# Second attention with its scores as float32r halves of 64 rows, two heads in the two halves of TensorE's rows

**Trace summary.** How to read it: one execution, slowest core, us unless ns; L and a number is a source line. 1 busy time by engine, 2 the same in 40 slices (tenths; PEclk the granted TensorE clock), 3 DMA queues, 4 the chain that set the end, 5 groups by cost and what they waited for, 6 DMA issues and landing times. The chain is left out here.

```text
span 1470.7 us, 25382 instructions
## 1 busy us (share of the span) xinstructions
PE 1337.8 (91%) x7972; PEld 612.8 (42%) x7972; DVE 969.7 (66%) x1769; ACT 879.0 (60%) x2377; POOL 172.0 (12%) x327
## 2 busy tenths in 40 slices
PE   4999999999797489999899989998999999999698
PEld 3777777778464112222222222222222222223466
DVE  4656665566678597888588858886878877750400
ACT  2666656667463106667567756765776676678442
POOL 3233333333302300000000000000000000001200
PEclk9999999999889558999799979998999999999799
DMA  3100000000000300000000000000000000000101
GB/s 74 62 9 9 7 6 8 2 3 1 1 1 12 114 11 1 17 14 5 18 17 1 17 18 1 17 17 18 1 17 17 11 8 17 2 1 1 49 0 29
DMA packets 21891, 23.36 MB, mean 16 GB/s; under 512 B 5640, under 2 KB 18184, under 8 KB 21522
## 3 DMA queue, kind: packets, MB, share of 16 engines
q1 hardware_dynamic: 21778, 21.94, 4.6%
HBM read 17.54 MB, written 4.19 MB: 15 GB/s over the span
## 5 line engine op out<-in xcount | busy, mean ns | idle before, releaser
L1137 ACT ACTIVATE pb<-psum 128x512 f32<-128x512 f32 x1024 | 554.4, 596 | 291.4 <-PE psum L1029 290.6
L1065 DVE TENSOR_REDUCE rowmax<-psum 128x1 f32<-128x1024 f32 x512 | 603.0, 1219 | 151.9 <-PE psum L983 151.3
L1029 PE MATMUL psum<-qf,kf 75*128 75x512 bf16 x1024 | 396.3, 395 | 15.2 <-issue 10.6
L983 PE MATMUL psum<-kf,qf 72*128 72x512 bf16 x1024 | 375.9, 409 | 30.7 <-DVE rowmax L1065 16.0
L1009 PE MATMUL psum<-pb,vx 128*32 128x512 f32 x2048 | 275.7, 616 | 0.6 <-ACT pb L1137 0.6
L1029 PEld LDWEIGHTS psum<-qf,kf 75*128 75x128 bf16 x1024 | 99.3, 98 | 392.9 <-ACT pb L1137 329.8
L499 ACT ACTIVATE pr<-psum,nmax 128x128 f32<-128x128 f32 x256 | 93.7, 366 | 116.9 <-DVE nmax L442 112.7
L983 PEld LDWEIGHTS psum<-kf,qf 72*128 72x128 bf16 x1024 | 99.8, 101 | 138.1 <-DVE rowmax L1065 62.8
L537 POOL TENSOR_TENSOR pr<-pr,rtotal 128x256 f32<-128x256 f32 (+1 forms) x256 | 110.5, 452 | 238.6 <-DVE rtotal L450 238.6
L441 DVE TENSOR_REDUCE nmax<-psum 128x2 f32<-128x256 f32 x128 | 53.8, 420 | 65.0 <-PE psum L310 59.7
L1154 POOL COPY vx<-v 128x128 f32 (+1 forms) x16 | 4.6, 293 | 720.1 <-PE psum L1009 720.1
(11 more groups left out here) (198 smaller groups left out, 1290.7 us busy)
## 6 DMA issues: line engine op xcount, KB each, us to landing
qf<-q_parts SPq DMA_DIRECT2D x48, 96.0 KB
kf<-k_parts SPq DMA_DIRECT2D x48, 96.0 KB
q_parts<-parts SPq DMA_DIRECT2D x4, 384.0 KB, 2.5
k_parts<-parts SPq DMA_DIRECT2D x4, 384.0 KB, 2.6
cos<-cos_table SPq DMA_DIRECT2D x1, 1024.0 KB, 5.1
sin<-sin_table SPq DMA_DIRECT2D x1, 1024.0 KB, 8.4
out<-x SPq DMA_DIRECT2D x1, 1024.0 KB, 5.1
w_cur<-in_L_attn_wq SPq DMA_DIRECT2D x8, 64.0 KB, 1.9
```

Of the source, the lines that this page charges most:

```text
L983: mm = nc.tensor.matmul(m.psum[:, M_B + (u % 2) * 2 + n % 2, :], qf[0:QROWS, b, t * P:(t + 1) * P], kf[0:QROWS, b, c * BANK:(c + 1) * BANK ...
L1029: nc.tensor.matmul(m.psum[:, bank, :], kf[:, b, t * P:(t + 1) * P], qf[:, b, c * BANK:(c + 1) * BANK], start=True, stop=True).then_inc(st_ ...
L1065: nc.vector.tensor_reduce(rowmax[:, u // 2, u % 2:u % 2 + 1], m.psum[:, M_B + (u % 2) * 2:M_B + (u % 2) * 2 + 2, :].rearrange("p b c -> p ...
L1137: nc.scalar.activation(pb[:, t % 2, c, :], m.psum[:, exp_bank(k, last)[0], :], ACT.Exp, scale=SCALE).then_inc(exp_ready, 1)
```

**Starting point.**

| what | value |
|---|---|
| median of 3 runs | 1472.51 us (1470.14 to 1473.41) |
| profiled execution, its time | 1472.52 us |
| profiled execution, span in the trace | 1470.7 us |
| busy share of the span: TensorE, VectorE, ScalarE | 91%, 66%, 60% |
| mean granted TensorE clock | 0.939 of full speed |
| first to last turned score matmul (L1029) | 550.9 to 1349.4 us |
| DMA over the span | 15 GB/s from HBM |

**Task.**

```python
q, k, v = (heads of x @ W.T + b)
q, k = _rope(q, k)
scores = jnp.einsum('bhnd,bhmd->bhnm', q, k) / jnp.sqrt(jnp.asarray(d, x.dtype))
attn = jax.nn.softmax(scores, axis=-1)
out = jnp.einsum('bhnm,bhmd->bhnd', attn, v)
return out.transpose(0, 2, 1, 3).reshape(B, N, H * d) @ Wo.T + bo
```

**Patch.** The parts become two float32r halves (one value and its remainder), so that a head needs 32 rows of products and two for the maximum, padded with zeros to 64 rows. Even heads lie on partitions 0 to 63, odd heads on 64 to 127. Each turned matmul of a head is followed at once by one row matmul of the next head, which lies in the other half. Three PSUM banks instead of two take turned scores in rotation, and the turned maxima and sums take their place in the same rotation. The sums of a head are turned in the second step of the next. VectorE's split of the maximum into three parts (four small operations) becomes one copy and one subtraction. Four float32 matmuls (`KICK`) run ahead of the first step. All device loops, those of the other stages too, are written out.

```diff
-PARTS = 3
+PARTS = 2
 QROWS = PARTS * PARTS * HD1
 KROWS = QROWS + PARTS
+HALFP = P // 2
...
-        parts = sb("parts", [P, 2, PARTS, N], BF16)
+        parts = sb("parts", [P, 2, PARTS, N], F32R)
...
-        qf = sb("qf", [KROWS, NB, N], BF16)
-        kf = sb("kf", [KROWS, NB, N], BF16)
+        qf = sb("qf", [P, SLOTS, N], F32R)
+        kf = sb("kf", [P, SLOTS, N], F32R)
...
-        M_B, E_B, A_B, T_B = 0, 4, 6, 7
+        M_B, A_B = 0, 6
+        TURNING = (4, 5, 7)
...
+        def group(h):
+            return h % 2 * HALFP
...
+        def bank_of(place):
+            return TURNING[place % 3]
...
-                mm = nc.tensor.matmul(m.psum[:, M_B + (u % 2) * 2 + n % 2, :], qf[0:QROWS, b, t * P:(t + 1) * P],
-                                      kf[0:QROWS, b, c * BANK:(c + 1) * BANK], start=True, stop=True)
+                mm = nc.tensor.matmul(m.psum[:, M_B + (u % 2) * 2 + n % 2, :], qf[g0:g0 + HALFP, b, t * P:(t + 1) * P],
+                                      kf[g0:g0 + HALFP, b, c * BANK:(c + 1) * BANK], start=True, stop=True)
...
+            def step(s):
+
+                h, t = s // NT, s % NT
+                g0, b = group(h), slot(h)
+                if t == 0:
+                    pe.wait_ge(max_rows_loaded, (h + 1) * 32)
+                for c in range(NC):
+                    bank = bank_free(exp_place(s, c))
+                    nc.tensor.matmul(m.psum[:, bank, :], kf[g0:g0 + HALFP, b, t * P:(t + 1) * P],
+                                     qf[g0:g0 + HALFP, b, c * BANK:(c + 1) * BANK], start=True, stop=True).then_inc(st_ready, 1)
+                    n = UNITS + LEAD + s * NC + c
+                    if n < H1 * UNITS:
+                        rows(n // UNITS, n % UNITS)
+                if s >= 1:
+                    weigh((s - 1) // NT, (s - 1) % NT)
+                if t == 1 and h >= 1:
+                    turn_sums(h - 1)
+                if t == NT - 3 and h + 1 < H1:
+                    turn_max(h + 1)
...
-            with pe.Fori(0, ROUNDS) as r:
-                for b in range(NB):
-                    head(r, b)
-            for h in range(ROUNDS * NB, H1):
-                head(h // NB, h % NB)
+            for _ in range(KICK):
+                nc.tensor.matmul(m.psum[:, A_B, :], m.ident[:, :], m.xnT[:, 0:BANK], start=True, stop=True)
+            for s in range(STEPS):
+                step(s)
+            weigh(H1 - 1, NT - 1)
+            turn_sums(H1 - 1)
...
-            with pe.Fori(0, LAST) as r:
+            for r in range(0, LAST):
                 for i in range(LAG, ROUND + LAG):
                     step(r, i)
```

More of the change, by code:

```diff
@@ L8 @@
 BF16 = mybir.dt.bfloat16
+F32R = mybir.dt.float32r
 U32 = mybir.dt.uint32
@@ L472, in _ @@
                 step(0, i)
-            with dve.Fori(0, LAST) as r:
+            for r in range(0, LAST):
                 for i in range(LAG, ROUND + LAG):
@@ L515, in _ @@
                 step(0, i)
-            with act.Fori(0, LAST) as r:
+            for r in range(0, LAST):
                 for i in range(LAG, ROUND + LAG):
@@ L529, in _ @@
             pool.wait_ge(zeroed, 4)
-            with pool.Fori(0, PAIRS) as p:
+            for p in range(0, PAIRS):
                 for w in range(NT):
@@ L819, in _ @@
                     nc.vector.tensor_copy(dst[:, :, k], src[:, :, 1 - k]).then_inc(swapped, 1)
[L820 to L844, removed]
@@ new lines, in _ @@
+            for u in range(JOBS):
+                i, c = u // NC, u % NC
+                dve.wait_ge(qk_ready, u + 1)
+                if u >= 2:
+                    dve.wait_ge(rot_ready, u - 1)
+                cols = slice(c * BANK, (c + 1) * BANK)
+                nc.vector.scalar_tensor_tensor(direct[:, u % 2, :], m.psum[:, 2 * (u % 3), :], biases[i][:, 0:1],
+                                               m.cos[:, cols], ALU.add, ALU.mult)
+                nc.vector.scalar_tensor_tensor(partner[:, u % 2, :], m.psum[:, 2 * (u % 3) + 1, :], biases_sw[i][:, 0:1],
+                                               m.sin[:, cols], ALU.add, ALU.mult).then_inc(partner_ready, 1)
+                dve.wait_ge(partner_ready, u + 1)
+                if u >= 3:
+                    dve.wait_ge(low_ready, u - 2)
+                nc.vector.tensor_tensor(rot[:, u % 3, :], direct[:, u % 2, :], partner[:, u % 2, :], ALU.add).then_inc(rot_ready, 1)
@@ L849, in _ @@
                                         m.psum[:, 6 + c % 2, :].rearrange("p (t d) -> p t d", d=D), bv, ALU.add).then_inc(v_saved, 1)
+        @block.scalar
+        def _(act):
+            for u in range(JOBS):
+                i, c = u // NC, u % NC
+                act.wait_ge(rot_ready, u + 1)
+                nc.scalar.activation(parts[:, i, 0, c * BANK:(c + 1) * BANK], rot[:, u % 3, :], ACT.Copy).then_inc(high_ready, 1)
         @block.gpsimd
@@ L854, in _ @@
                 i, c = u // NC, u % NC
-                pool.wait_ge(part2, u + 1)
+                pool.wait_ge(high_ready, u + 1)
                 cols = slice(c * BANK, (c + 1) * BANK)
[L857 to L870, removed]
+                nc.gpsimd.tensor_tensor(parts[:, i, 1, cols], rot[:, u % 3, :], parts[:, i, 0, cols].bitcast(F32),
+                                        ALU.subtract).then_inc(low_ready, 1)
         @block.sync
@@ L897, in sem @@
             return ctx.enter_context(nc.semaphore(name))
-        qf = sb("qf", [KROWS, NB, N], BF16)
-        kf = sb("kf", [KROWS, NB, N], BF16)
-        vx = sb("vx", [P, NB, NT, VCOLS])
-        pb = sb("pb", [P, 2, NC, BANK])
[L903 to L907, removed]
+        SLOTS = 2
+        VB = 3
+        qf = sb("qf", [P, SLOTS, N], F32R)
+        kf = sb("kf", [P, SLOTS, N], F32R)
+        vx = sb("vx", [P, VB, NT, VCOLS])
+        pb = sb("pb", [P, 2, NC, BANK])
+        rowmax = sb("rowmax", [P, 2, NT, 2])
+        nmax = sb("nmax1", [P, 2 * NT])
+        nT = sb("nT", [HALFP, P], F32R)
         acc = sb("acc", [P, BANK])
         rsum = sb("rsum", [P, NT])
-        loaded = [sem(f"qk_loaded{b}") for b in range(NB)]
-        ones_loaded = sem("ones_loaded")
-        nparts_zeroed = sem("nparts_zeroed")
+        loaded = [sem(f"qk_loaded{b}") for b in range(2 * SLOTS)]
+        edge_rows = sem("edge_rows")
+        nmax_zeroed = sem("nmax_zeroed")
         vx_zeroed, vx_ready = sem("vx_zeroed"), sem("vx_ready")
         rows_ready, rows_reduced = sem("rows_ready"), sem("rows_reduced")
-        nmax_ready, npart1, nrest1, npart2, npart3 = sem("nmax_ready"), sem("npart1"), sem("nrest1"), sem("npart2"), sem("npart3")
+        nmax_ready, nhigh_ready = sem("nmax_ready"), sem("nhigh_ready")
         nT_ready, nT_saved, max_rows_loaded = sem("nT_ready"), sem("nT_saved"), sem("max_rows_loaded")
@@ L920, in attn1_block @@
         block = ctx.enter_context(nc.Block())
[L923 to L927, removed]
-        M_B, E_B, A_B, T_B = 0, 4, 6, 7
+        M_B, A_B = 0, 6
+        TURNING = (4, 5, 7)
         UNITS = NT * NC
         HALVES = 2 * NT
-        ROUNDS = H1 // NB - 1
         LEAD = 12
+        STEPS = H1 * NT
         LOAD = 16 * 2 * PARTS
-        def exp_bank(k, last):
-            return (M_B + k % 4, 4) if last else (E_B + k % 2, 2)
+        KICK = 4
@@ new lines, in group, with slot, load_count, exp_place @@
+        def group(h):
+            return h % 2 * HALFP
+        def slot(h):
+            return h // 2 % SLOTS
+        def load_count(h):
+            return LOAD + (h // 4) * (LOAD + 16)
+        def exp_place(s, c):
+            return 1 + NC * s + c + max(0, (s - 2) // NT) + min(H1 - 1, (s + 2) // NT)
+        def max_place(g):
+            return exp_place(NT * g - 3, NC - 1) + 1 if g else 0
+        def sum_place(h):
+            return exp_place(min(NT * (h + 1) + 1, STEPS - 1), NC - 1) + 1
@@ L941, in _, with load @@
+        def bank_of(place):
+            return TURNING[place % 3]
+        read_by = {max_place(g): (nT_saved, g + 1) for g in range(H1)}
+        read_by.update({sum_place(h): (att_ready, h + 1) for h in range(H1)})
+        read_by.update({exp_place(s, c): (exp_ready, s * NC + c + 1) for s in range(STEPS) for c in range(NC)})
         @block.sync
         def _(sp):
-            def load(h, b):
+            def load(h):
+                g0, b = group(h), slot(h)
+                hd = slice(h * HD1, (h + 1) * HD1)
@@ L956, in _ @@
-            for b in range(NB):
[L957 to L972, removed]
+                    part = slice(g0 + j * PARTS * HD1, g0 + (j + 1) * PARTS * HD1)
+                    q = m.q_parts[j, hd, :].rearrange("(o d) n -> o d n", o=1).broadcast_to([PARTS, HD1, N])
+                    sp.dma_start(qf[part, b, :].bitcast(F32), q).then_inc(loaded[h % 4], 16)
@@ new lines, in load, with max_rows @@
+                    sp.dma_start(kf[part, b, :].bitcast(F32), m.k_parts[:, hd, :]).then_inc(loaded[h % 4], 16)
+                if h >= 4:
+                    sp.dma_start(qf[g0 + QROWS:g0 + KROWS, b, :].bitcast(F32),
```

(223 more changed lines are left out.)

55 lines of the change are left out of this document (14 added, 41 removed).

**Predicted.** TensorE bound the second attention; after the change VectorE would, at 2.62 us a step. 621 + 46 = 667 us plus 15 us allowed, against 798.5 us, saves about 116 us: 1358 us, range 1320 to 1460 us.

**Effect.** The edit saved 5.5% of the run time.

The changed kernel takes 1389.91 us (1388.91 to 1391.71, 4 runs) against 1471.72 us before (4 runs); the ratio is 0.9445, 95% interval 0.9429 to 0.9462. It is 82 us faster. The profiled execution has a span of 1387.1 us, 83.6 us less than before.

A forecast was written before the change was run, and what follows sets the result against it.

The forecast's parts named there:

- If a pair takes no more than one bfloat16 matmul: Second attention: two side-by-side score matmuls cost at most one bfloat16 matmul, about 0.23 us; condition for TensorE's 1.9 us step.
- The sum of 1.9 us for TensorE's step: Second attention: four pairs at 0.23 us plus 1.00 us of weighing make TensorE's step 1.9 us.
- VectorE sets the pace: Second attention: with TensorE at 1.9 us, VectorE's two maxima, 2.44 us, bound the step, which becomes 2.62 us.
- 0.06 us of imperfect overlap: Second attention: estimated addition to VectorE's 2.44 us step for imperfect overlap, 0.06 us.
- 0.12 us for the end of a head: Second attention: VectorE's work at the end of a head adds some 0.12 us to its 2.44 us step.
- 237 steps: Second attention: about 237 of the 256 steps have VectorE's maxima, forecast at 2.62 us each, 621 us.
- the last 19 steps: Second attention: the other 19 of 256 steps go at ScalarE's 2.4 us, 46 us.
- 15 us allowed for boundaries and the start: Second attention: allowance of 15 us for head boundaries and the start, beyond the 667 us of steps.
- its upper end: Top of the range, 1460 us: float32r pairs take twice as long, a step is 2.84 us, about 1450 us.
- 798.5: Second attention: the 798.5 us before, against which the forecast set 667 us and 15 us, saving about 116 us.
- The small changes in the projection and the loops should nearly cancel: Projection and loops: the change's small effects there should nearly cancel, beside the saving of about 116 us.
- The clock, named as the strongest way to a slower kernel: Second attention: less busy TensorE might get 1.2 GHz, 3.8 us a step; for half the steps, about 1510 us.

**Why the prediction held, and where it did not.**

The main cause of the 82 us is that the score matmuls of two heads run side by side in the two halves of TensorE's rows. With the halves alone undone, all heads in rows 0 to 63, the step went from 2.67 back to 3.03 us and a head from 44.63 to 49.37 us, 70 us over all the steps. The time of that kernel was 1473.91 us, of which some 14 us are the longer zeroing of its buffers.

**"If a pair takes no more than one bfloat16 matmul" held.** Within a burst pairs start 0.23 us apart, the distance of single bfloat16 matmuls before. The Trainium skill, "TensorE: Matmul & The Clock Gate", section "Packing small matmuls — row/col tiling", says that matmuls in distinct row groups run concurrently; the trace agrees, with both of a pair at 802.84 us. The sum of 1.9 us for TensorE's step was short by some 0.2 us, though: the first score matmul after a weighing takes 0.34 us to the next, and the last 0.33 us to the weighing. That did not set the step.

**"VectorE sets the pace" was wrong, and is the step that failed.** The prediction took VectorE's two maxima, 2.44 us, as the new bound of the step, and put the wait for PSUM banks at nothing. The ordinary step measured 2.67 us, and it is a chain: 1.00 us of weighing, 0.59 us from the first pair to its exponential, 0.66 us until the fourth pair can start, which has had to wait for the first pair's bank because only three banks rotate, and 0.42 us to the next weighing. VectorE idles 0.31 us in each step. The last head shows it without any maxima for VectorE to take: 2.66 us. Two runs confirm it. With a fourth bank in the last head its step fell to 2.12 us. With the first exponential of each step cut to 128 columns, and VectorE's work as it was, the step fell to 2.43 us and the kernel to 1342.68 us. In that kernel VectorE did become the bound: its step was 2.34 us in the last head, without maxima, and 2.43 us with them. So the prediction named the bound that comes next.

**Three steps of each head run one matmul at a time.** The prediction took every step's pairs as side by side. The row matmuls lead by a head and three steps, so in the last three steps of a head both matmuls of a pair lie in the same half, and these take 3.03 us; this holds for 14 heads: 3 x 0.36 x 14 = 15 us.

**The sum.** A step was forecast at 2.62 us on average: 2.44 us of maxima, 0.06 us of imperfect overlap and 0.12 us for the end of a head. Measured were 44.6 / 16 = 2.79 us: 2.67 us, and 0.12 us for the end of a head, where the three slow steps and the turned maxima and sums add 1.9 us. That the 0.12 us agree is luck, for they were forecast as VectorE's work and are TensorE's. What the step was short by, 0.17 us, is thus the chain through the banks, and over 237 steps makes 40 us. On the last 19 steps 2.66 us against 2.4 us is another 5 us; the 15 us allowed for boundaries and the start were not needed on top. So the steps took 709.5 us where 682 were forecast, and the time was 1389.91 us where 1358 was forecast.

The time fell inside the range, but not for the reason of the range: its upper end stood for float32r pairs that take twice as long, and they do not. Nor does the forecast's own sum give about 1450 us for that case: 256 steps of 2.84 us and 15 us make 742 us, 56 us less than 798.5, or about 1416 us.

**"The small changes in the projection and the loops should nearly cancel" was wrong for the loops.** Writing out the loops of the old kernel alone saved 17.8 us. The forecast replaced the whole of the old 798.5 us by new steps and so counted the loop turns in without naming them. The Trainium skill, "Runtime: NRT & Kernel Launch", section "Instruction fetch mechanics", says that a taken branch to a target outside the current window of two pages breaks the sequential prefetch and stalls. The trace fits that with 3.57 us of TensorE waiting at a turn, but shows no cause for the wait.

**The clock, named as the strongest way to a slower kernel, did not act.** The granted clock was 1.00 throughout the steps. Without the four matmuls ahead of them the clock rose all the same after two slow steps, and the time was 1385.47 us in one run. The way exists, however: with the weighing moved ahead of the fourth pair the step was 3.27 us, and there the clock fell to 0.50 in two heads and cost about 5 us each time.

What makes up the 82 us: the 70 us of the halves and the 17.8 us of the loops, less 8.0 us for the last head, which had four banks for its turned scores in the old kernel and has three now, and 4.4 us for the four matmuls, make about 75 us. Sums and maxima turned later gain, and single float32r steps that are longer (3.03 us against 2.94) lose; together a head takes 49.37 us with the halves undone and 49.69 us in the old kernel with its loops written out, about 5 us over 15 heads. The last 2 us were not taken apart.

**What to carry to other kernels.**

When one engine gets faster, count the buffers between it and its readers before naming the next bound: a rotation of three for four tiles made a chain of 2.67 us where no engine needed more than 2.44 us. The bound that had been named, VectorE, came next, at 2.43 us, once the chain was shorter. The cheapest test for who sets the pace is a place where one suspect has nothing to do, as VectorE in the last head. For work packed side by side, follow which group each partner belongs to over the whole loop; a lead of a few tiles put a fifth of the pairs back into one group.

**What the runs showed of the hardware that was not expected.**

- A float32r matmul of 64 rows and 512 columns follows the one before it by 0.23 us in the same half, as bfloat16 of 72 and 75 rows did, though its weights take 184 ns to load and those of bfloat16 98 ns. The load starts together with the running matmul in the same rows (one step of the kernel with all heads in one half shows both at 901.47 us).
- A turn of a device loop cost 7 to 10 us, far more than its own 3.5 us of waiting: the granted clock fell from 1.00 to 0.50 in it, and the weighings that followed the first two turns were 5.4 and 4.0 to 4.2 us apart instead of 2.9.
- The same bfloat16 step took 2.94 us in written-out code and 2.89 us in the loop, and so it did within the old kernel, whose last heads stand outside the loop, at a granted clock of 1.00 in both; the runs do not say why.
